# Latent attention stage: order of loads, head maps made on chip, and a new order of ropes, values, context and masks

## The chip, the cores and the metric

One Trainium2 chip, eight cores. Each core computes one batch element of the same program; the cores share nothing but the memory. The metric is the device time of the slowest core, in microseconds, and the time before is the median of three runs.

## The reference

A decoder of four layers on x (8, 128, 128) with a context of the same shape. Each layer is x + attn(norm(x)), x + cross(norm(x), context), x + ffn(norm(x)). The change touches the very first of these twelve stages, an attention whose heads of 8 numbers are lifted into a latent space of 32 numbers:

```python
qkv = x @ c_attn_w.T + c_attn_b            # x: the normalised rows, 16 heads of 8
q_lat = q @ q2l_w.T + q2l_b                # 8 -> 32 per head
k_lat = k @ kv2l_w.T + kv2l_b
v_lat = v @ kv2l_w.T + kv2l_b
q_lat = q_lat * cos + _rotate_half(q_lat) * sin
k_lat = k_lat * cos + _rotate_half(k_lat) * sin
q_for_k = q_lat @ wqk_w.T + wqk_b
att = softmax(where(causal, einsum('bhql,bhkl->bhqk', q_for_k, k_lat) * L ** -0.5, -inf))
y = einsum('bhqk,bhkl->bhql', att, v_lat) @ l2o_w.T + l2o_b
return y.transpose(0, 2, 1, 3).reshape(B, T, C) @ cproj_w.T + cproj_b
```

The other eleven stages (cross attentions, a hinge network, a phase memory, quantised networks, a recurrence, experts) are not touched.

## The kernel before

Each of the five engines has one instruction list; every stage appends its part to each list, and the engines wait for one another by counting semaphores that a first pass of the builder numbers. All orders are written out by hand. `fill(pe, bank, n)` issues n matmuls of zeros into an unused part of PSUM; they compute nothing. `FILLS` says how many stand at each place.

All weights come as packs, tables of 128 rows laid out on the host, one load for each pack and one semaphore for each load (`loaded[...]`). SyncE (SP) issues x, C, the context, R, L0, V0, the row biases and then the packs of the later layers; ScalarE (ACT) issues Q and U ahead of its own work. C holds the 128x128 identity and two small masks; Q the query and key projections and the bias columns; U the value projection and the maps of value and output; R the four rope maps, each already spread block by block over 128x128; L0 the cosine and sine tables; V0 the causal mask, `wqk` and the output projection.

The stage on core 1, in the order of TensorE's list (function `tensor` of `latent_stage`, L701 to L772):

- `fill` with `FILLS["start"]` = 9 matmuls of 512 columns; then a wait for C, and in `ln_tensor` (L238 to L241) a wait for the normalised rows and their transpose through the identity. VectorE copies the result (`xnT`).
- A wait for U, `mixed` (L707, the product of value map and output map), one filler, a wait for Q, then the query projection (L712) and the key projection (L714).
- `joined` (L718, eight instructions), the value map joined with the output map; the value bias as one matmul of 128 rows (L720) and four of 32 rows (L723), all summed in one PSUM column; the wait for the context and its transpose (L726).
- The ropes (L697). Four heads' worth of rows (32) at a time, the query or key rows are multiplied by a rope map: `q_first` and `q_second`, then, when ACT has copied the context, `k_lat` and `k_swap`. One f32 matmul shows as two instructions, so the four ropes are 32 of them.
- Two fillers of 256 columns, the value matmul (L736), the map of the queries through `wqk` (L741).
- Masks. A score bank is started by a matmul that writes the causal mask (`by_key_masks`, L386, for scores by query; `by_key_turned_masks`, L390, for the turned scores by key): three L386, four L390, one L386.
- The scores (L754), the turned scores (L405), the shift by the lowest score of each query (L416), which waits for GpSimd or VectorE to split that number in two (L459, L461), then sums and weighted values (L423, L429), the output (L764 to L771).

VectorE, in order: the layer norm, `xnT`, the key bias (L631), the four rope products with cosine or sine (L639; the third also waits for ACT's copy of the values), their sum (L643), the lowest scores (L471). ACT: one table load, the layer norm's logarithm and exponential (L216, L218), bf16 copies of the identity (L653, L654), `mixed` (L659), the query bias (L661), after the context's transpose `joined`, the value bias and the context (L663 to L667), the values (L670), the bf16 mask (L672), the mapped queries (L675), the exponentials (L447). GpSimd: zero fills of small tables and of five value tables (L682 to L688), the splits, and the key blocks of the next stage (L573, a spread of 128 columns over four slots times a mask of slots).

## Time and profile before

| | us |
|---|---|
| median of three runs (211.75 to 211.94) | 211.86 |
| the profiled execution, whole | 211.83 |
| its span, slowest core (core 1) | 210.0 |
| spans of the other seven cores | 207.3 to 207.9 |
| TensorE busy on core 1 | 193.5 |
| VectorE / ACT / GpSimd busy on core 1 | 99.3 / 83.4 / 28.2 |

The span is the time from the first to the last instruction of one core; the whole time of the execution is 1.83 us longer. A busy TensorE includes fillers. The chain of waits walks back from the last instruction to what released it at each step; positions in it are in microseconds from the start of the span, and can stand up to some tenths behind the start of the same instruction in the timeline, since matmuls overlap. DMA landings are counted from the issue.

### The profile page before, as it was taken

Reading aid. Unit: us, or ns where it says so; the run is one execution under the profiler, and the core shown is the slowest. Engines: PE = TensorE matmul, PEld = TensorE weight load, DVE = VectorE, ACT = ScalarE, POOL = GpSimd, SP = SyncE. Lnnn points to the kernel's source line nnn. Section 1 sums busy time; section 2 is a strip of 40 time slices with the busy share of each in tenths; the row PEclk is TensorE's granted clock in tenths of the full one; section 3 lists DMA queues with packets and bytes.
Section 4 is the critical chain, followed back from the end, with each engine's and each line's share of the span. In section 5 each row is a group of like instructions: output and inputs, shape, how many; then the busy total and the mean of one; then the engine's idle time right before and its main releaser. Section 6 shows DMA issues by size and latency. Waiting matters only on the chain.

```text
span 210.0 us, 5756 instructions; the slowest of 8 cores (207.3 to 210.0 us)
## 1 busy us (share of the span) xinstructions
PE 193.5 (92%) x2497; PEld 102.3 (49%) x2497; DVE 99.3 (47%) x282; ACT 83.4 (40%) x295; POOL 28.2 (13%) x69
## 2 busy tenths in 40 slices
PE   7999989999899889999999999999999998998973
PEld 2748658765375343333334333333574474753431
DVE  2167262646553732600804998000714955337554
ACT  3324434985143373333332333333555441519230
POOL 5002129159220001000001000000300000100000
PEclk9999999999999999999999999999999999999999
DMA  6990000399200000000000000000000000000000
GB/s 115 289 304 38 3 0 3 122 328 350 106 3 0 0 3 0 3 3 3 0 3 5 5 0 3 3 3 0 5 3 0 0 0 3 0 3 0 0 0 14
DMA packets 2191, 9.05 MB, mean 43 GB/s; under 512 B 243, under 2 KB 1267, under 8 KB 1779
## 3 DMA queue, kind: packets, MB, share of 16 engines
q1 hardware_dynamic: 1878, 8.36, 12.3%
q10 hardware_dynamic: 288, 0.33, 0.7%
q8 instruction: 19, 0.31, 0.6%
q14 instruction: 6, 0.05, 0.1%
HBM read 8.63 MB, written 0.07 MB: 41 GB/s over the span
## 4 chain that ended last, share of the span: by engine, by line
PE 79%; DVE 10%; issue 3%; ACT 3%; DMA 2%; POOL 2%; SPq 0%; DVEq 0%; POOLq 0%
PE psum L235 16%; PE psum L1451 14%; PE psum L229 7%; PE psum L416 5%; PE psum L1688 3%; PE psum L423 2%; PE psum L396 2%; DMA weights_C<-in_C 2%; PE psum L429 2%; PE psum L264 1%; DVE lowest L471 1%; PE psum L1698 1%; PE psum L241 1%; PE psum L249 1%; PE psum L1670 1%
## 5 line engine op out<-in xcount | busy, mean ns | idle before, releaser
L235 PE MATMUL psum<-zeros 128*32 128x320 bf16 x250 | 54.0, 297 | 0.0
L1430 ACT ACTIVATE scratch<-psum 128x1 f32<-128x1 f32 x128 | 21.9, 171 | 48.1 <-PE psum L1451 47.5
L1451 PEld LDWEIGHTS psum<-scratch,weights_L 128*32 128x32 f32 x1016 | 20.0, 108 | 43.1 <-ACT scratch L1430 42.5
L229 PE MATMUL psum<-zeros 128*128 128x512 bf16 x132 | 35.8, 399 | 1.0 <-DVE zeros L621 1.0
L1451 PE MATMUL psum<-scratch,weights_L 128*32 128x1 f32 x1016 | 30.8, 180 | 2.0
L229 PEld LDWEIGHTS psum<-zeros 128*128 128x128 bf16 x132 | 12.9, 104 | 14.7 <-issue 3.5
L447 ACT ACTIVATE probs<-psum 128x512 f32<-128x512 f32 x20 | 11.0, 597 | 18.9 <-PE psum L416 18.9
L185 ACT ACT_TABLE_LOAD x12 | 15.4, 1283 | 1.8 <-PEq L1970 1.6
L235 PEld LDWEIGHTS psum<-zeros 128*32 128x32 bf16 x250 | 15.5, 96 | 0.0
L471 DVE TENSOR_REDUCE lowest<-psum 128x4 f32<-128x512 f32 x20 | 12.5, 682 | 5.9 <-PE psum L396 4.1
L416 PE MATMUL psum<-minus,lowest 128*128 128x128 bf16 x160 | 11.0, 220 | 1.4 <-POOL lowest L461 1.4
L573 POOL TENSOR_TENSOR key_blocks_L<-keysT_L,weights_C 128x512 f32<-128x512 f32 x4 | 4.2, 1039 | 49.7 <-DVE keysT_L L560 29.6
L416 PEld LDWEIGHTS psum<-minus,lowest 128*128 128x128 bf16 x160 | 9.0, 98 | 3.4 <-POOL lowest L461 2.3
L459 POOL CAST lowest<-lowest 128x4 bf16<-128x4 f32 x15 | 2.8, 188 | 50.9 <-DVE lowest L471 49.7
L216 ACT ACTIVATE log_var<-moments,ln_eps 128x1 f32<-128x1 f32 x11 | 3.2, 294 | 15.5 <-DVE moments L201 15.1
L423 PE MATMUL psum<-probs,sum_blocks 128*32 128x128 f32 x160 | 8.2, 276 | 0.0
L1688 PE MATMUL psum<-weights_M,normedT_padded 128*128 128x512 f32 x16 | 7.4, 604 | 0.0
L340 ACT ACTIVATE probs<-psum,lowest 128x128 f32<-128x128 f32 x16 | 5.6, 378 | 3.4 <-DVE lowest L354 3.4
L922 DVE COPY raw_qT<-psum 128x120 f32<-128x120 f32 x1 | 0.3, 282 | 13.3 <-PE psum L899 13.3
L486 DVE TENSOR_TENSOR resultT<-psum,inversesT 128x128 f32<-128x128 f32 x4 | 1.2, 292 | 10.9 <-ACT inversesT L481 10.9
L205 DVE TENSOR_SCALAR normed<-psum,moments,rstd 128x128 f32<-128x128 f32 x9 | 3.7, 409 | 4.5 <-ACT rstd L218 4.5
L199 DVE BATCH_NORM_STATS2 stats<-psum 128x6 f32<-128x128 f32 x9 | 2.7, 299 | 6.4 <-PE psum L884 2.3
(412 smaller groups left out, 292.6 us busy)
## 6 DMA issues: line engine op xcount, KB each, us to landing
weights_L<-in_L SPq DMA_DIRECT2D x1, 2369.0 KB, 10.8
weights_M<-in_M SPq DMA_DIRECT2D x1, 2248.0 KB, 16.6
weights_X<-in_X SPq DMA_DIRECT2D x1, 1089.0 KB, 11.3
weights_L<-in_L SPq DMA_DIRECT2D x1, 613.0 KB, 8.3
weights_X<-in_X SPq DMA_DIRECT2D x1, 463.0 KB, 7.5
weights_L<-in_L SPq DMA_DIRECT2D x1, 448.0 KB, 11.7
weights_R<-in_R SPq DMA_DIRECT2D x1, 256.0 KB, 5.3
weights_U<-in_U ACTq DMA_DIRECT2D x1, 192.5 KB, 4.5
```

Of the source, the lines that this page charges most:

```text
L185: act.preload_act_table_set(name)
L229: pe.matmul(target, zeros16[:], over_slots(zeros16[:])[:, 0:target.shape[-1] // T], start=True, stop=True)
L235: pe.matmul(psum[32 * j:32 * j + 32, n, 0:5 * 64], zeros16[:, 0:32], zeros16[:, 0:64].unsqueeze(1).broadcast_to([128, 5, 64]), start=True, ...
L340: last = act.activation(probs[:, g, j], score_bank(g, j), ACT.Exp, bias=lowest[:, h:h + 1], scale=-1.0, accum_out=sums[:, h:h + 1])
L396: pe.matmul(bank(g), query[part], keys[part].rearrange("p j k -> p (j k)"), start=not filled, stop=True, skip_group_check=True).then_inc(p ...
L416: last = pe.matmul(scores_of(g)[:, j], lowest16[:, part, h:h + 1].broadcast_to([128, T]), minus16[:], start=False, stop=part == 1, skip_gr ...
L423: last = pe.matmul(psum[LAT * j:LAT * j + LAT, 2, 0:128], sum_blocks[:, LAT * g:LAT * g + LAT], probs[:, g, j], start=first, stop=g == ROU ...
L447: act.activation(probs[:, g].rearrange("p j k -> p (j k)"), bank(TURNED[g]), ACT.Exp, scale=-1.0).then_inc(act_done, A.step(f"{s}.exp{g}"))
L471: vec.tensor_reduce(lowest[:, SLOTS * g:SLOTS * g + SLOTS], slots(bank(g)), AXIS_X, ALU.min).then_inc(vec_done, V.step(f"{s}.lowest{g}"))
L1430: act.activation(states[:, t:t + 1], bank(2)[:, t:t + 1], ACT.Tanh).then_inc(state_made, 1)
L1451: last = pe.matmul(psum[32 * j:32 * j + 32, 2, t:t + 1], W("L2", "wh", 32 * j, 32), states[:, t - 1:t], start=False, stop=True, skip_group ...
L1688: pe.matmul(hidden_bank(e), normedT, W("M2", "experts", e * 2 * EH, 2 * EH), start=False, stop=True).then_inc(pe_done, P.step(f"{s}.hidden ...
```

## The change

It touches the stage `latent_stage`, the packs, and one helper:

- C keeps only the identity and is issued first on ACT, then U (its `l2o` 32 columns instead of 128), then R. Q goes to SP, behind x; L0, V0, then the context follow. R now holds two compact maps of 64 columns, and the two small masks that C had.
- GpSimd spreads the compact maps over the heads with two masked products into `head_maps`, after two of the four zero fills of the context's value tables; the two other fills come behind. The ropes read `head_maps`.
- The first half of the value bias is four matmuls of 32 columns ahead of the transposed rows, taken by ACT (`bias_first`); the second half is added there later. The key projection goes ahead of the query projection.
- The value matmul stands between query ropes and key ropes, followed by three fillers; the key ropes wait for ACT's value copy.
- The context's transpose stands behind the first three masks, ACT's copy of it behind the mapped queries.
- Of the four turned masks, two stand behind the scores, the two others are added to their banks right ahead of their shifts (`late_mask`).
- One start filler fewer, one rope filler more.

```diff
-    "C": [("identity", 128), ("slot", SLOTS), ("less", 2)],
+    "C": [("identity", 128)],
-    "U": [("lat_k", 128), ("l2o", ROUNDS * LAT), ("wv", D), ("v_b", 1)],
-    "R": [("q_first", 128), ("q_second", 128), ("k_lat", 128), ("k_swap", 128)],
+    "U": [("lat_k", 128), ("l2o", LAT), ("wv", D), ("v_b", 1)],
+    "R": [("q_maps", 2 * LAT), ("k_maps", 2 * LAT), ("slot", SLOTS), ("less", 2)],
-FILLS = dict(turned=1, ropes=2, ..., start=9, ...
+FILLS = dict(turned=1, ropes=3, ..., start=8, ...
             def shift(g):
+                if late_mask is not None and g not in masked:
+                    pe.matmul(bank(TURNED[g]), late_mask[:], over_slots(ident16[:]), start=False, stop=False,
+                              skip_group_check=True)
             def scalar(act):
-                act.dma_start(weights["Q"][:], packs["Q"]).then_inc(loaded["Q"], 16)
+                act.dma_start(weights["C"][:], packs["C"]).then_inc(loaded["C"], 16)
                 act.dma_start(weights["U"][:], packs["U"]).then_inc(loaded["U"], 16)
+                act.dma_start(weights["R"][:], packs["R"]).then_inc(loaded["R"], 16)
...
                 act.copy(mixed, mixed_bank).then_inc(act_done, A.step(f"{s}.mixed"))
+                act.wait_ge(pe_done, P.after(f"{s}.bias_first"))
+                act.activation(bias_first, bias_bank, ACT.Identity, bias=W("Q", "l2o_b")).then_inc(
+                    act_done, A.step(f"{s}.bias_first"))
...
-                act.wait_ge(pe_done, P.after("contextT"))
+                act.wait_ge(pe_done, P.after(f"{s}.bias"))
                 act.copy(joined.rearrange("p (g c) -> p g c", g=ROUNDS), joined_banks).then_inc(
                     act_done, A.step(f"{s}.joined"))
-                act.activation(value_bias, bias_bank, ACT.Identity, bias=W("Q", "l2o_b")).then_inc(
+                act.activation(value_bias, bias_bank, ACT.Identity, bias=bias_first).then_inc(
                     act_done, A.step(f"{s}.value_bias"))
-                act.copy(contextT[:], context_bank).then_inc(act_done, A.step("contextT"))
...
                     act_done, A.step(f"{s}.q_map"))
+                act.wait_ge(pe_done, P.after("contextT"))
+                act.copy(contextT[:], context_bank).then_inc(act_done, A.step("contextT"))
             def gpsimd(pool):
-                for p in packs_with_context:
+                for p in packs_with_context[:2]:
+                    pool.memset(values[p][:], 0.0)
+                pool.wait_ge(loaded["R"], 16)
+                pool.tensor_tensor(
+                    head_maps[:, 0:256].rearrange("p (j m l) -> p j m l", j=SLOTS, m=2),
+                    W("R", "q_maps").rearrange("p (m l) -> p m l", m=2).unsqueeze(1).broadcast_to([128, SLOTS, 2, LAT]),
+                    slot_mask.unsqueeze(2).unsqueeze(3).broadcast_to([128, SLOTS, 2, LAT]), ALU.mult).then_inc(
+                    pool_done, G.step(f"{s}.q_maps"))
+                pool.tensor_tensor(
+                    head_maps[:, 256:512]...
+                    pool_done, G.step(f"{s}.k_maps"))
+                for p in packs_with_context[2:]:
                     last = pool.memset(values[p][:], 0.0)
             def tensor(pe):
...
+                for g in range(ROUNDS):
+                    last = pe.matmul(bias_bank[part], W("U", "l2o"), W("Q", "k_lat_b"), start=True, stop=True, ...)
+                last.then_inc(pe_done, P.step(f"{s}.bias_first"))
+                fill(pe, bank(7), FILLS["turned"])
                 pe.wait_ge(vec_done, V.after(f"{s}.xnT"))
+                pe.matmul(k_bank, W("Q", "wk"), normedT, start=True, stop=True).then_inc(pe_done, P.step(f"{s}.k"))
                 pe.matmul(first_q_bank, W("Q", "wq"), normedT, start=True, stop=True).then_inc(
                     pe_done, P.step(f"{s}.q"))
-                pe.matmul(k_bank, W("Q", "wk"), normedT, start=True, stop=True).then_inc(pe_done, P.step(f"{s}.k"))
-                pe.wait_ge(act_done, A.after(f"{s}.mixed"))
+                pe.wait_ge(act_done, A.after(f"{s}.bias_first"))
...
-                pe.matmul(bias_bank, W("U", "l2o"), W("Q", "k_lat_b"), start=True, stop=False, skip_group_check=True)
...
-                pe.wait_ge(loaded["ctx"], 16)
-                pe.transpose(context_bank, context[:], ident).then_inc(pe_done, P.step("contextT"))
                 pe.wait_ge(vec_done, V.after(f"{s}.k"))
-                pe.wait_ge(loaded["R"], 16)
+                pe.wait_ge(pool_done, G.after(f"{s}.q_maps"))
                 pe.wait_ge(act_done, A.after(f"{s}.q"))
                 rope(pe, "q_first")
                 rope(pe, "q_second")
-                pe.wait_ge(act_done, A.after("contextT"))
+                pe.wait_ge(act_done, A.after(f"{s}.value_bias"))
+                pe.matmul(value_bank, normedT, joined, start=True, stop=True, skip_group_check=True).then_inc(
+                    pe_done, P.step(f"{s}.v"))
+                fill(pe, bank(6)[:, 256:512], FILLS["ropes"])
+                pe.wait_ge(pool_done, G.after(f"{s}.k_maps"))
+                pe.wait_ge(act_done, A.after(f"{s}.v"))
                 rope(pe, "k_lat")
                 rope(pe, "k_swap")
-                fill(pe, bank(6)[:, 256:512], FILLS["ropes"])
-                pe.matmul(value_bank, normedT, joined, start=True, stop=True, skip_group_check=True).then_inc(
-                    pe_done, P.step(f"{s}.v"))
...
                 pe.wait_ge(vec_done, V.after(f"{s}.k_swap"))
-                by_key_turned_masks(pe, causal16, range(ROUNDS))
+                pe.wait_ge(loaded["ctx"], 16)
+                pe.transpose(context_bank, context[:], ident).then_inc(pe_done, P.step("contextT"))
...
+                by_key_turned_masks(pe, causal16, (0, 1))
+                pe.wait_ge(act_done, A.after("contextT"))
...
-                by_key_tensor(pe, s, latent(q_map), latent(k_lat), values["self"], True)
+                by_key_tensor(pe, s, latent(q_map), latent(k_lat), values["self"], (0, 1), causal16)
...
             def _(sync):
                 sync.dma_start(residual[:], x_dram).then_inc(loaded["x"], 16)
-                sync.dma_start(weights["C"][:], packs["C"]).then_inc(loaded["C"], 16)
-                sync.dma_start(context[:], ctx_dram).then_inc(loaded["ctx"], 16)
-                sync.dma_start(weights["R"][:], packs["R"]).then_inc(loaded["R"], 16)
+                sync.dma_start(weights["Q"][:], packs["Q"]).then_inc(loaded["Q"], 16)
                 sync.dma_start(weights["L0"][:], packs["L0"]).then_inc(loaded["L0"], 16)
                 sync.dma_start(weights["V0"][:], packs["V0"]).then_inc(loaded["V0"], 16)
+                sync.dma_start(context[:], ctx_dram).then_inc(loaded["ctx"], 16)
```

The bank of the context's transpose and the column of the value bias move to other PSUM banks, and the host's tables follow the new packs.

## Rows read from the trace of the kernel before

**Rows 1.** Cores: span and mean granted clock of each core.
```profile
core 1: 210.0 us, clock 1.000
...
core 4: 207.9 us, clock 1.000
...
core 6: 207.5 us, clock 1.000
```

**Rows 2.** Chain of waits, core 1: start, us, what (engine, tile, line).
```profile
6.06 0.32 PE psum L707 x2
6.38 0.43 PE psum L229
...
8.31 0.52 PE psum L720 x2
8.83 0.21 PE psum L723 x8
9.03 0.41 PE psum L726
9.44 2.02 PE psum L697 x32
11.46 0.54 PE psum L229 x2
12.00 0.43 PE psum L736 x2
12.43 1.39 PE psum L741 x4
13.82 0.75 PE psum L386 x3
14.57 0.86 PE psum L390 x4
15.44 0.22 PE psum L386
15.65 1.14 PE psum L754 x32
```

**Rows 3.** Chain of waits, core 6.
```profile
7.76 0.70 PE psum L697 x16
...
13.03 1.14 PE psum L754 x32
```

**Rows 4.** Timeline, core 1: start, us, engine, line, operation, [idle before <- releaser].
```profile
0.97 4.02 PE L229 MATMUL psum<-zeros 128*128 128x512 bf16 x9 [0.97 <-DVE zeros L621]
...
1.15 0.45 ACTq L650 DMA_DIRECT2D weights_U<-in_U  x1
...
4.26 0.34 DVE L205 TENSOR_SCALAR normed<-residual,moments,rstd 128x128 f32<-128x128 f32 x1 [0.60 <-ACT rstd L218]
...
5.59 0.47 PE L241 MATMUL psum<-weights_C,normed 128*128 128x128 f32 x1 [0.59 <-DMA weights_C<-in_C]
...
12.83 1.41 DVE L639 SCALAR_TENSOR_TENSOR scratch<-psum,weights_Q,weights_L 128x512 f32<-128x512 f32 x2 [0.68 <-ACT values_self L670]
...
18.05 2.29 PE L416 MATMUL psum<-minus,lowest 128*128 128x128 bf16 x32 [0.40 <-POOL lowest L461]
```

**Rows 5.** Timeline, core 2: the start fillers.
```profile
0.97 3.40 PE L229 MATMUL psum<-zeros 128*128 128x512 bf16 x9 [0.97 <-DVE zeros L621]
```

**Rows 6.** DMA issues of cores 1, 0 and 5, in this order: queue, KB, us to landing.
```profile
weights_U<-in_U ACTq DMA_DIRECT2D x1, 192.5 KB, 4.5
...
weights_Q<-in_Q ACTq DMA_DIRECT2D x1, 132.0 KB, 2.6
...
weights_U<-in_U ACTq DMA_DIRECT2D x1, 192.5 KB, 3.8
...
context<-in_ctx SPq DMA_DIRECT2D x1, 64.0 KB, 4.9
```

**Rows 7.** Line L573, core 1: GpSimd's masked spread of 128x512, ns min/median/max.
```profile
L573 POOL TENSOR_TENSOR key_blocks_L<-keysT_L,weights_C x4: 1038/1039/1039, 24.2 to 113.6; 128x512 f32<-128x512 f32 x4
```

50 lines of the change are left out of this document (29 added, 21 removed).

## The prediction

> **What bounds the kernel now.** I read the cores first, then the chain of waits of the slowest one through the first attention stage, then the same chain on a core of usual length, then the timeline and the landings of the loads. The metric is the slowest core, and here that is core 1 alone: 210.0 us, where the next longest has 207.9 [rows 1]. The profiled execution took 211.83 us, 1.83 us more than that span, and the median of the runs shown is 211.86 us, so a sum made against 211.83 stands for the median as well.
>
> Where does core 1 lose its 2.1 us? In the stage that is changed. Its first score matmul (L754) stands at 15.65 us in its chain; on core 6, whose span is 2.5 us shorter [rows 1], it stands at 13.03 us [rows 2, 3], so nearly the whole difference lies ahead of it. Two things make the difference. The identity (pack C) lands late: the layer norm's transpose (L241) waits for it until 5.59 us, although the normalised rows are ready at 4.26 + 0.34 = 4.60 us, and TensorE stands idle 0.59 us [rows 4]. And TensorE stays slow: a filler of 512 columns takes 0.43 us on core 1 (1.2 columns per ns, the lower of its two levels, 1.2 GHz), a mask of 512 columns takes 0.86/4 = 0.215 us at 14.57 us (the upper level, 2.4 GHz), and half of the 32 rope matmuls takes 1.01 us where core 6 needs 0.70 us [rows 2, 3]. The granted clock reads 1.000 throughout [rows 1], so only durations show the level. Core 2 already passes to the upper level inside the nine start fillers (3.40 us against 4.02 us on core 1) [rows 4, 5]; core 1 does so only near 13.8 us, in the map matmuls L741 or the masks behind them [rows 2]. From 5.59 us to 15.65 us core 1's chain is TensorE without a hole, so what leaves TensorE's order there leaves the time, as long as no load or other engine takes its place.
>
> **The change part by part, on core 1.** "Before" times are chain positions in [rows 2].
>
> 1. Loads. C moves from second on SP to first on ACT, where Q landed 2.6 us after its issue [rows 6]: C is there by about 3.3 us, and the transpose starts when the rows are ready, 4.65 us, ending at 5.1. Then TensorE needs U, and now Q too, which takes C's old place as second on SP. The two second loads were C and U, 67 + 192.5 KB (a column of a pack is 0.5 KB); they become Q and U, 132 + 144.5 KB (U has 289 columns instead of 385), 17 KB more; but the first pair shrinks from x and Q, 196 KB, to x and C, 128 KB. U, issued at 1.15 us [rows 4], landed 4.5 us later on core 1 (5.65 us) and 3.8 us later on core 0 (4.95 us); the slowest landing of a like place is the context on core 5, 4.9 us, which would give 6.05 us [rows 6]. I take 5.4 us, between the rows of U, and keep 4.95 to 6.05 us. ACT issues one more load (C, U, R instead of Q, U), 0.45 us by U's row, while it has nothing but its table load to do; the layer norm's first ACT step comes only after the statistics.
>
> C's queue is the place where the Trainium skill speaks against the change. DMA: Bandwidth & Descriptors, section Issuing engines are not separate DMA queues, says that loads started from several engines interleave on the same 16 DMA engines, and that this saves only issue time. By that C would gain only the 0.45 us of one issue, the transpose would start near 5.14 us, end near 5.61 us, 0.21 us behind U's 5.4 us, and the sum below would give 211.0 us. I keep 4.65 us, since a load in exactly that place landed at 3.3 us.
>
> 2. From U to the ropes. Mixed 0.32 us (L707), the four new bias matmuls as eight halves of 32 columns like L723, 0.21 us, one filler 0.43 us: the first projection starts at 5.4 + 0.32 + 0.21 + 0.43 = 6.36 us instead of 6.38 + 0.43 = 6.81 us, 0.45 us earlier. Behind the projections and the joined weights, L720 (0.52 us) is gone and the context's transpose (L726, 0.41 us) is moved away [rows 2]. The ropes start 0.45 + 0.52 + 0.41 = 1.38 us earlier, at 8.06 us.
>
> 3. Does GpSimd deliver in time? The ropes newly wait for q_maps, a masked spread of 128x256. GpSimd's nearest row is the masked spread of 128x512, 1039 ns [rows 7]; half of that and a fixed part gives some 0.6 us, bounds 0.5 to 1.04 us. R shrinks from 256 to 67 KB and becomes third on ACT, issued behind U at 1.15 + 0.45 = 1.6 us; with the context's 4.9 us, the slowest third load that I have [rows 6], it lands by 6.5 us and q_maps stands by 7.1 to 7.6 us. On core 1 that hides under the projections by at least 0.4 us; on a fast core, whose ropes could start near 6.9 us, it may show. k_maps and the two last zero fills queue behind on GpSimd; k_maps has two more microseconds. If R came later than 7.0 us, this cover would be gone and every late tenth would count. These GpSimd steps cost nothing in the sum.
>
> 4. Ropes, values, keys. Query ropes 8.06 to 9.07 us (half of 2.02). Then the value matmul 0.43 us and three fillers of 0.27 us, under which ACT takes the values; then the key ropes 1.01 us, to 11.32 us. Before, the map started at 12.43 us; now it starts behind the key ropes, 1.11 us earlier. VectorE's key steps no longer wait for the value copy, which held them to 12.83 us [rows 4]; they start near 11.5 us, and with 1.41 us for the two products and half of that for the sum they end at 13.6 us.
>
> 5. Before the scores. Map 1.39 us, three masks 0.75 us. The four turned masks (0.86 us) leave, the context's transpose comes in (0.12 to 0.41 us, by L726 as upper end; I take 0.25), mask 0 stays. With each piece at its old speed the scores start at 11.32 + 1.39 + 0.75 + 0.25 + 0.22 = 13.93 us. If the rise of the clock instead stays near 13.8 us, three masks cost 1.29 instead of 0.75 us and the scores start at 14.47 us. I take the middle, 14.20 us: 1.45 us before 15.65 us. VectorE's 13.6 us is not in the way.
>
> 6. Behind the scores the masks come back. Two turned masks stand between scores and turned scores, 0.43 us, in the 0.40 us for which TensorE waited for the lowest score on GpSimd [rows 4]: cost 0.03 us. The two others stand inside the shifts, 0.43 us, on a stretch of TensorE that feeds the sums directly; bounds 0 (under GpSimd's splitting of the next lowest) and 0.43 us. I take 0.35 us. Sum 0.38 us. The other four engines have no part in what follows.
>
> Sum: -1.45 + 0.38 = -1.07 us, 211.83 - 1.07 = 210.76 us, or 210.8. Bounds: landing 4.95 or 6.05 us (0.45 less, 0.65 more), clock ±0.27 us, late masks 0.35 less or 0.08 more. Not all ends fall together, so the own range of this case is 210.0 to 211.4 us.
>
> **The rivals.**
>
> No late core. Core 1's rise follows on an idle TensorE. The change takes the 0.59 us wait away and puts 0.52 + 0.41 = 0.93 us less of small matmuls ahead of the ropes. If every core then rises early, the time is that of the next longest core, 207.9 + 1.83 = 209.7 us [rows 1], less that core's own gain. On core 6 the ropes' start falls from 7.76 to about 6.9 us, the scores gain 0.86 - 0.25 = 0.6 us more as the turned masks go and the context comes, 0.4 us is given back: 1.0 us, so 208.7 us. Against it: there is one start filler fewer, and TensorE still waits for U from 5.1 to 5.4 us. The Trainium skill, TensorE: Matmul & The Clock Gate, Part 1, calls the throttled state the default which activity releases; by that rule fewer holes speak for this rival, and core 1 against core 2 bears it out only in part, since their fillers were the same.
>
> The gain is eaten by the loads. U or Q lands at 6.05 us, the ropes lose 0.65 us, and the clock's rise stays at 13.8 us (0.27 us): 210.76 + 0.92 = 211.7 us, no change. For it: C's place was the slowest on core 1. It decides when the later of U and Q comes after about 5.8 us. Also here falls a GpSimd that serves the ropes only after 9 us, the change not doing what it says.
>
> Slower: the rise comes later than the scores. The hole before U falls where the start fillers used to be, and the small matmuls keep the lower level. Then the 32 score matmuls (1.14 us) and the 32 turned ones of the same shape run like the ropes on core 1 against core 6, 2.02 against 1.40 us for 32 [rows 2, 3]: +0.5 us each; the two turned masks cost 0.43 us more. With the 0.27 us for the masks ahead that is 1.7 us: 212.5 us. It decides when no rise has come by about 15.5 us. Against it: behind the ropes there is a long dense stretch (map, masks), in which core 1 rose.
>
> **How the numbers follow.** Forecast 210.8 us: 0.62. No late core, 208.7 us: 0.18. Eaten by the loads, 211.7 us: 0.10. Later rise, 212.5 us: 0.10. A measurement of this kernel tells about 0.2% (0.42 us) from no change, so the first two are faster (0.80), the third is the same (0.10), the last slower (0.10). The range runs from 208.5 to 212.0 us and leaves out the last case and the low side of the second.
>
> **What would show it.** On the slowest core: the transpose near 4.65 us and released by the rows, not by C; the first projection near 6.4 us; query ropes near 8.1 us, not released by GpSimd; key steps on VectorE released by the key ropes; scores near 14.2 us; no idle time ahead of the shifts; one filler-wide mask more in each of the two last shifts. I am wrong if the ropes wait for GpSimd or R, if the first projection does not move because U or Q is the new C, or if the spans of the eight cores no longer hold one that stands 2 us apart (then the second rival, or the last where several stand apart).

## The result, and the profile after

The changed kernel takes 212.7 us (median of 20 runs) against 211.9 us for the kernel before on the same chip; the ratio is 1.0051 with an interval of 1.0033 to 1.0069. It is slower by half a per cent. Comparisons and the medians of the table below leave disturbed runs out.

The profiled execution took 213.58 us, one of the longer ones: its slowest core, 211.7 us, stands 0.8 us above the slowest core of a median run (210.9 us). The cores come first (span, mean granted clock):

```profile
core 0: 209.9 us, clock 0.982
core 1: 209.8 us, clock 1.000
core 2: 209.0 us, clock 0.992
core 3: 210.3 us, clock 0.981
...
core 5: 209.8 us, clock 1.000
core 6: 211.7 us, clock 0.997
core 7: 210.0 us, clock 0.981
```

Before, one core stood at 210.0 us and the next at 207.9 us [rows 1]. Now seven stand between 209.0 and 210.3 us, and one at 211.7 us. So the loss is not one core's bad luck: the usual core has become as long as the late one was. The granted clock is a second sign, as three cores show 0.98; but cores 1 and 5 are as long at 1.000, so the mean clock finds only some of the cores that are slow.

**The slowest core.** Its chain of waits through the stage (start, us, what):

```profile
1.15 5.24 DMA weights_U<-in_U
...
6.43 0.64 PE psum L733 x2
...
7.83 0.43 PE psum L743 x2
...
9.47 1.17 PE psum L723 x16
10.64 0.72 PE psum L762 x2
...
12.01 1.17 PE psum L723 x16
13.18 1.91 PE psum L772 x4
15.08 1.26 PE psum L386 x3
...
16.67 1.10 PE psum L786 x32
```

The chain begins with a transfer: U, which lands at 6.39 us. The first projection (L743) starts at 7.83 us, where L712 stood at 6.81 us; the ropes (L723) at 9.47 us, where they stood at 9.44 us [rows 2]. What the change took out of TensorE's order is there, but U's landing ate it. Behind the ropes every piece still goes at 1.2 GHz: 16 rope matmuls take 1.17 us, the map 1.91 us, three masks 1.26 us, where the masks took 0.75 us on core 1 before. The rise comes only behind these masks; the scores run fast (1.10 us for 32), but start at 16.67 us, 1.02 us later than before.

The idle time ahead of U, and that ahead of the ropes, stand in the timelines. Core 6 of the changed kernel (start, us, engine, line, operation, idle before and its releaser):

```profile
4.62 0.45 PE L241 MATMUL psum<-weights_C,normed 128*128 128x128 f32 x1
6.43 0.64 PE L733 MATMUL psum<-weights_U 128*128 128x32 f32 x2 [1.37 <-DMA weights_U<-in_U]
```

The transpose no longer waits for the identity on any core (on cores 1 and 5 it waits 0.21 and 0.50 us for the normalised rows). The hole of 0.59 us ahead of it [rows 4] is gone, and one of 1.37 us stands behind it. That one is there on all eight cores, 0.44 us at the least. The DMA issues of this core (KB, us to landing) tell why:

```profile
weights_U<-in_U ACTq DMA_DIRECT2D x1, 144.5 KB, 5.2
weights_Q<-in_Q SPq DMA_DIRECT2D x1, 132.0 KB, 4.5
weights_R<-in_R ACTq DMA_DIRECT2D x1, 67.0 KB, 5.9
weights_C<-in_C ACTq DMA_DIRECT2D x1, 64.0 KB, 2.4
```

Over the eight cores C came down from 3.3 to 4.4 us to 2.3 to 2.9 us. U, though it is 48 KB smaller, went from 3.8 to 4.5 us to 4.1 to 5.2 us, Q from 2.4 to 3.2 us to 2.8 to 4.6 us, and R, a quarter of its old size, from 4.9 to 5.3 us to 5.2 to 6.1 us. C won, and the others paid; e1_old_loads below puts the order back and sees U and Q earlier again. The Trainium skill (DMA: Bandwidth & Descriptors, Issuing engines are not separate DMA queues) says that loads of several engines share the same DMA engines, and that another issuing engine saves only the issue time. The trace agrees in that what one load gained another lost: on core 1 C went from 4.4 to 2.6 us and Q from 2.6 to 4.3 us. C gained 1.8 us there, four times the 0.45 us of one issue, but it also moved to the first place of its queue, and no run here tells the two apart.

**A core that had risen.** Core 0, timeline of TensorE:

```profile
4.47 0.30 PE L241 MATMUL psum<-weights_C,normed 128*128 128x128 f32 x1
5.30 0.41 PE L733 MATMUL psum<-weights_U 128*128 128x32 f32 x2 [0.53 <-DMA weights_U<-in_U]
...
7.66 1.24 PE L723 MATMUL psum<-scratch 32*128 32x128 f32 x16 [0.50 <-ACT small L677]
...
11.37 1.98 PE L772 MATMUL psum<-scratch,weights_V 128*64 128x512 f32 x4
```

and the same core in windows (window, its us, then busy us and count of PE, PEld, DVE, ACT and POOL, granted clock, DMA share, GB/s):

```profile
6.00:7.00 1.00, 1.00 (x20) 0.81 (x20) 0.35 (x1) 0.53 (x2) 0.05 (x1) 1.00 1.27 365
7.00:8.00 1.00, 0.50 (x12) 0.45 (x16) 0.00 (x0) 0.48 (x3) 1.00 (x2) 0.84 0.81 232
8.00:9.00 1.00, 1.00 (x17) 0.78 (x14) 0.00 (x0) 0.00 (x0) 1.00 (x3) 0.50 0.94 267
...
12.00:14.00 2.00, 2.00 (x6) 0.28 (x3) 1.61 (x3) 0.61 (x1) 0.00 (x0) 0.50 0.99 309
14.00:15.00 1.00, 1.00 (x8) 0.39 (x6) 0.00 (x0) 0.24 (x2) 0.00 (x0) 0.75 0.83 266
```

This core had risen inside the start fillers, as its transpose of 0.30 us shows. Then it stands idle twice, 0.53 us for U and 0.50 us ahead of the ropes, and the granted clock goes to 0.50 until 14 us. Ropes, values, map and masks run at 1.2 GHz, and the scores start at 15.0 us, where core 6 of the kernel before had them at 13.03 us [rows 3]. Cores 3 and 7 do the same, core 2 for a shorter time. The view puts the hole ahead of core 0's ropes down to a ScalarE step (L677), but the query ropes do not wait for that step. They wait for GpSimd's query maps, which ended at 7.56 us, 0.10 us before the ropes start. On core 3 the view names GpSimd itself, first its own row, then TensorE's:

```profile
7.82 0.61 POOL L704 TENSOR_TENSOR scratch<-weights_R 128x256 f32<-128x256 f32 x1 [5.17 <-DMA weights_R<-in_R]
...
8.54 1.24 PE L723 MATMUL psum<-scratch 32*128 32x128 f32 x16 [1.27 <-POOL scratch L704]
```

**Behind the scores.** Core 6's chain goes on so:

```profile
17.77 0.54 PE psum L390 x2
18.31 1.10 PE psum L405 x32
19.41 1.00 PE psum L419 x16
...
21.08 0.22 PE psum L410
21.29 0.45 PE psum L419 x8
21.74 0.34 PE psum L426 x5
```

From the scores to the weighing it is 21.74 - 16.67 = 5.07 us. On core 1 of the kernel before, the weighing began at 20.34 us, 4.69 us behind its scores:

```profile
18.05 2.29 PE psum L416 x32
20.34 0.36 PE psum L423 x8
```

The difference is 0.38 us, and nothing is idle ahead of the shifts (L419). Of it, 0.34 us stand between the scores and the shifts (19.41 - 16.67 = 2.74 us, before 18.05 - 15.65 = 2.40 us), where the first two masks (L390) take 0.54 us, and 0.04 us in the shifts with their late masks (21.74 - 19.41 = 2.33 us, before 2.29 us).

### The profile page after: what moved, and what is told of

It reads as the page before. It is cut to its first block, busy times and chain, and to the rows that moved or that the text cites. A ratio compares the mean times of both kernels' runs of the same rounds, so it can differ in the third digit from the quotient of the medians.

```text
span 211.7 us, 5770 instructions; the slowest of 8 cores (209.0 to 211.7 us)
## 1 busy us (share of the span) xinstructions
PE 194.1 (92%) x2501; PEld 102.4 (48%) x2503; DVE 99.3 (47%) x282; ACT 83.7 (40%) x296; POOL 29.3 (14%) x71
## 4 chain that ended last, share of the span: by engine, by line
PE 79%; DVE 10%; issue 3%; ACT 3%; DMA 2%; POOL 1%; ACTq 0%; DVEq 0%; POOLq 0%
PE psum L235 16%; PE psum L1485 14%; PE psum L229 7%; PE psum L419 4%; PE psum L1722 3%; DMA weights_U<-in_U 2%; PE psum L426 2%; PE psum L396 2%; PE psum L432 2%; PE psum L264 1%; PE psum L1732 1%; PE psum L723 1%; PE psum L249 1%; PE psum L405 1%; DVE lowest L474 1%
## 5 line engine op out<-in xcount | busy, mean ns | idle before, releaser
L229 PE MATMUL psum<-zeros 128*128 128x512 bf16 (+1 forms) x132 | 35.6, 398 | 1.5 <-DVE zeros L628 1.0
L419 PE MATMUL psum<-minus,lowest 128*128 128x128 bf16 x160 | 11.0, 220 | 1.0 <-POOL lowest L464 1.0
L576 POOL TENSOR_TENSOR key_blocks_L<-keysT_L,weights_R 128x512 f32<-128x512 f32 x4 | 4.2, 1039 | 50.0 <-DVE keysT_L L563 29.6
L419 PEld LDWEIGHTS psum<-minus,lowest 128*128 128x128 bf16 x160 | 9.1, 98 | 2.8 <-POOL lowest L464 1.6
L956 DVE COPY raw_qT<-psum 128x120 f32<-128x120 f32 x1 | 0.3, 283 | 13.3 <-PE psum L933 13.3
L459 POOL TENSOR_SCALAR lowest<-lowest,rstd_wide 128x4 f32<-128x4 f32 x3 | 0.9, 298 | 35.4 <-DVE lowest L474 35.4
```

Source lines behind the costliest of these rows:

```text
L229: pe.matmul(target, zeros16[:], over_slots(zeros16[:])[:, 0:target.shape[-1] // T], start=True, stop=True)
L419: last = pe.matmul(scores_of(g)[:, j], lowest16[:, part, h:h + 1].broadcast_to([128, T]), minus16[:], start=False, stop=part == 1, skip_gr ...
```

## The experiments

The theory: three edits open holes in TensorE's work (eight start fillers instead of nine, U landing late, query ropes waiting for R and GpSimd), and it is the clock in or after these holes that costs the time: a core that has not risen stays at 1.2 GHz, a core that has risen falls back. The rivals: the loads cost by themselves, GpSimd's spread costs, or the new order of work costs. The expectations call the theory A; in the first four it names only the two waits, not the missing start filler.

In the table, "typical" is the median span over all cores of all runs, and "late" is how many of the eight cores lie above 209.2 us in one run, on average. "Bridge" means fillers of 512 columns ahead of the wait for U and ahead of the query ropes. The time is a median, while the ratio, given by its interval, lies near that of the means, so that a few long runs weigh in it (e4, e7). Times of different batches are not to be compared with each other; the ratios are.

| kernel | loads | start | bridge U, ropes | us | ratio to before | typical | late |
|---|---|---|---|---|---|---|---|
| changed | new | 8 | 0, 0 | 212.70 | 1.0033 to 1.0069 | 210.0 | 6.7 |
| e1 | old | 8 | 0, 0 | 211.87 | 0.9994 to 1.0048 | 208.45 | 3.6 |
| e2, maps loaded | new | 8 | 0, 0 | 212.56 | 1.0024 to 1.0072 | 210.0 | 6.2 |
| e3, maps loaded | old | 8 | 0, 0 | 211.79 | 0.9985 to 1.0025 | 209.4 | 4.4 |
| e4 | new | 8 | 3, 3 | 211.07 | 0.9961 to 1.0042 | 208.1 | 0.4 |
| e5 | old | 9 | 2, 2 | 209.76 | 0.9915 to 0.9983 | 207.5 | 0 |
| e6, maps loaded | old | 9 | 2, 2 | 210.74 | 0.9936 to 0.9992 | 207.5 | 0.1 |
| e7 | new | 8 | 3, 0 | 210.75 | 0.9961 to 1.0041 | 207.6 | 0.6 |
| e8 | new | 8 | 0, 3 | 214.12 | 1.0096 to 1.0153 | 210.55 | 4.8 |
| e9 | old | 9 | 0, 0 | 211.85 | 0.9958 to 1.0019 | 207.4 | 1.8 |
| e10 = before | old | 11 | 0, 0 | 210.45 | 0.9911 to 0.9957 | 208.0 | 0.3 |
| e11 = before | old | 6 | 0, 0 | 212.46 | 1.0002 to 1.0051 | 209.8 | 6.4 |
| e12 = e5, masks early | old | 9 | 2, 2 | 210.50 | 0.9916 to 0.9972 | 207.7 | 0.2 |
| e13 | old | 11 | 0, 2 | 209.85 | 0.9905 to 0.9962 | 207.45 | 0 |
| e14 = e10 | old | 11 | 0, 0 | 210.08 | 0.9919 to 0.9977 | 207.8 | 0.1 |

The kernel before, in the batches of e1 to e4, e5 to e8, e9 to e12 and e13 to e14: 212.05, 211.02, 212.10 and 211.71 us, typical 208.1, 207.7, 208.1 and 207.8 us, late 1.6, 0.7, 1.8 and 0.8.

**e1_old_loads**: only the order of the loads goes back.

```diff
 act:
-C, U, R
+Q, U
 sync:
-x, Q, L0, V0, context
+x, C, context, R, L0, V0
```

> The changed kernel with only the order of the loads put back (Q, U on ACT; x, C, context, R, L0, V0 on SP); packs, GpSimd's spread and the new order of work stay. Theory A (the two new waits of TensorE, for U and for q_maps, keep or throw its clock at the lower level): U comes no later than 4.6 us after issue and Q well before it, so the first wait shrinks, but R goes fourth on SP and q_maps comes later, near 8.2 us; cores that rise early fall again, typical core 209.5 to 210.5 us, time 212 to 213 us. Rival B (the order of the loads alone is the loss, through U and Q): the typical core returns to 207.6 us or less and the time to 210 to 211.5 us. Rival C (the new order of matmuls and the late masks cost it): no change, 212.7 us, with U earlier all the same.

Measured: between theory A and rival B. Most of what was lost in the typical core came back (208.45 us, against 210.0 us changed and 208.1 us before), and no gain over the kernel before. U landed 2.8 to 4.6 us after its issue instead of 4.1 to 5.2 us, Q 2.5 to 3.4 us instead of 2.8 to 4.6 us. So the order of loads is a large part of the cause, and not all of it: four cores of the profiled run (0, 1, 4 and 5) still fell to a granted clock of 0.50. Cores 2, 3 and 6, which rose early and stayed up, ended at 206.8 to 207.0 us, below every core of the kernel before (207.3 us at the least).

**e2_no_spread**: R holds the maps ready spread, and GpSimd makes none.

```diff
-"R": [("q_maps", 2 * LAT), ("k_maps", 2 * LAT), ...],
+"R": [("q_first", 128), ("q_second", 128), ("k_lat", 128), ("k_swap", 128), ...],
-pe.wait_ge(pool_done, G.after(f"{s}.q_maps"))
+pe.wait_ge(loaded["R"], 16)
```

> The changed kernel with the four rope maps loaded ready spread (R 259 KB instead of 67 KB) and no spread on GpSimd; R stays third on ACT, all else as changed. Theory A: the ropes wait for R itself; if 259 KB lands less than 0.7 us later than 67 KB did (5.9 us after issue), the ropes start earlier than now and the time falls by up to 0.5 us; if later, it rises. Rival B (GpSimd's spread is what loses the time): ropes at 7.5 us or sooner, typical core back to 208 us, time under 211.5 us. Rival C: no change, 212.7 us.

Measured: as slow as the changed kernel, typical 210.0 us, as rival C has it. Taking GpSimd's 0.61 us out brings nothing back; on cores that have risen, the ropes then wait for R itself, 259 KB in the same place, which lands 6.1 to 7.3 us after its issue. Core 4 of this run, timeline:

```profile
8.04 0.73 PE L713 MATMUL psum<-scratch,weights_R 32*128 32x128 f32 x16 [1.30 <-DMA weights_R<-in_R]
```

It had no wait for U, and one of 1.30 us here; its granted clock was 0.71 from 8 to 10 us and 0.50 from 10 to 12 us. One hole is enough, if it is long.

**e3_order_alone**: both together, so that only the order of work (with eight start fillers) is new.

```diff
 both diffs of e1_old_loads and e2_no_spread
```

> Loads in the old order and rope maps loaded ready spread; what stays of the change is the order of work alone (bias split, key projection first, values ahead of key ropes, context and masks late, fillers 8 and 3), with C and U small. Theory A: TensorE waits only for C as before, the clock rises on most cores before the ropes and stays: typical core 207 to 207.6 us, time 210.5 to 211.5 us, at or below the kernel before. Rival C (the order of work and the late masks cost it): the cores stay at 209 us or more and the time at 212.5 us or more.

Measured: no difference from the kernel before in time, and a typical core at 209.4 us, where theory A had 207 to 207.6 us, since it took the wait for C to be the only one. The new order alone still has holes: on cores 2 and 4 the ropes waited 1.06 and 1.16 us for R and the clock fell behind that, as in e2_no_spread. The old order had the context's transpose and L720 in that place, 0.93 us of work for TensorE [rows 2].

**e4_bridge**: the changed kernel, with work that changes nothing put into both holes.

```diff
+fill(pe, bank(1), 3)
 pe.wait_ge(loaded["U"], 16)
...
+fill(pe, bank(1), 3)
 pe.wait_ge(pool_done, G.after(f"{s}.q_maps"))
```

> The changed kernel with three fillers of 512 columns more ahead of the wait for U and three more ahead of the query ropes, so that TensorE works through both waits. Theory A: the clock rises on nearly all cores by 7 us and no core's granted clock falls to 0.5 between 7 and 14 us; the map takes 1.1 us instead of 1.9 us; typical core 208 to 209 us, time 210 to 211.5 us. Rival D (the waits themselves are the loss and the clock only follows): the fillers take nothing away, typical core 209.9 us or more, time 212.7 to 213.5 us.

Measured: in the profiled run the granted clock is 1.00 in every window up to 18 us on every core, and the three fillers ahead of the ropes take 0.82 us on all eight, the time of the upper level (1.46 us at the lower one, e8_bridge_ropes below). The scores start at 12.7 to 13.3 us, in the changed kernel at 14.0 to 16.6 us. All eight spans lie between 207.6 and 208.3 us, and the typical core went from 210.0 to 208.1 us. Work was only added, and 1.9 us went away, so the waits are not what costs, but the clock that goes with them. The loads are as late as in the changed kernel (U 4.65 us after its issue in the median of the cores, there 4.55 us; R 5.3 to 6.2 us). The time still does not tell from the kernel before: some runs hold a single core at 209 us or above.

**e5_old_loads_bridge** and **e6_order_bridge**: the same cure on e1_old_loads and e3_order_alone, with nine start fillers.

```diff
-start=8
+start=9
+fill(pe, bank(1), 2)
 pe.wait_ge(loaded["U"], 16)
...
+fill(pe, bank(1), 2)
 (the wait for the query ropes)
```

> Order of loads put back, as in the run e1_old_loads, nine start fillers as before, and two fillers of 512 columns ahead of the wait for U and two ahead of the query ropes. Theory A (the changed kernel loses by the holes that late transfers tear into TensorE's work, and by the clock that falls in them): no granted clock under 0.95 between 5 and 14 us on most cores, a typical core at 206.5 to 207.3 us (e1_old_loads: 208.45 over its runs), and the time at 209.5 to 210.5 us, or up to 211.5 if one late core stays. Rival B (the clock falls for a reason outside this stage's holes, such as the transfers themselves or which core it is): cores still fall to 0.50, typical core 208 to 208.5, time 211.5 to 212. Rival C (the fillers cost what they save): no fall, but typical core at 207.5 or above, time 211 or above.

> The new order of the work alone (loads as before, rope maps loaded ready spread) with nine start fillers and the same two bridges of two fillers. Theory A: no fall of the clock, typical core 206.5 to 207.5 us (without the bridges, e3_order_alone: 209.4), time 209.5 to 210.5, the same as e5_old_loads_bridge within 0.5 us, as spreading the maps on GpSimd would then be worth nothing. Rival D (the smaller R is worth something by itself): e5_old_loads_bridge is ahead of this by 0.5 us or more, with ropes here waiting on R by 0.5 us or more on most cores. Rival B: typical core stays above 209, time 211.5 to 212.

Measured: both beat the kernel before, and e5_old_loads_bridge has no core above 209.2 us in ten runs. Its typical core, 207.5 us, lies a little above the range that theory A gave, and the time of e6_order_bridge, 210.74 us, a little above its own. Its slowest profiled core (core 4, 208.0 us), chain of waits:

```profile
0.97 4.02 PE psum L229 x9
4.99 0.29 PE psum L241
5.28 0.85 PE psum L229 x2
6.13 0.17 PE psum L733 x2
...
12.91 1.10 PE psum L787 x32
```

It is TensorE up to the scores at 12.91 us, but for two pieces of 0.12 and 0.11 us, although this core, too, ran all nine start fillers at 1.2 GHz (4.02 us). It rose by the end of the bridge ahead of U, behind which the mixed matmul (L733) takes 0.17 us. Between the two runs typical cores are equal (207.5 us) and the intervals overlap. The medians of the times lie 0.98 us apart, more than the 0.5 us of rival D, but the means only 0.44 us, and on no profiled core of e6_order_bridge do the ropes wait for R, which rival D needs. So spreading the maps on GpSimd is worth nothing that these runs can tell, and rival D is not borne out.

**e7_bridge_u** and **e8_bridge_ropes**: one bridge each.

```diff
 e7: of e4_bridge, only the fill ahead of loaded["U"]
 e8: of e4_bridge, only the fill ahead of q_maps
```

> The changed kernel with three fillers ahead of the wait for U alone; the ropes still wait for the maps with an idle TensorE. If the hole at U is what keeps or throws the clock: typical core 208 to 208.5 us as with both bridges (208.1), mean granted clock under 0.985 on under a tenth of the cores. If the hole at the ropes throws it: typical core 209.5 to 210, low clock on a third of the cores or more, falls that begin after 7.5 us. If both do: between, 208.7 to 209.5.

> The changed kernel with three fillers ahead of the query ropes alone; the wait for U is idle. If the hole at the ropes throws the clock: typical core 208 to 208.5 us, mean granted clock under 0.985 on under a tenth of the cores. If the hole at U does it: typical core 209.5 to 210, with cores that rise only after 13 us or fall before 7.5 us. If both do: between, 208.7 to 209.5, and the late cores of the changed kernel (rise at 13.5 us and later) stay.

Measured: the hole at U decides for the typical core. With it filled, that core has 207.6 us and none of the cores a mean clock under 0.985, even where the ropes still wait. Core 0 of e7_bridge_u, timeline:

```profile
7.65 0.73 PE L723 MATMUL psum<-scratch 32*128 32x128 f32 x16 [0.59 <-ACT small L677]
```

and its window from 8 to 10 us, with the columns of core 0 above:

```profile
8.00:10.00 2.00, 1.84 (x36) 1.26 (x29) 1.41 (x2) 0.46 (x2) 1.09 (x3) 1.00 0.97 291
```

It stood idle 0.59 us, a little longer than core 0 of the changed kernel in the same place, and did not fall. So the second hole alone, at this length, did no harm here; on core 0 of the changed kernel it stood behind a first one. No length can be read from that as a limit: core 3 of e1_old_loads waited 0.25 and 0.63 us in two holes and stayed up. With only the ropes' hole filled the kernel is worse than with none. Core 6 of e8_bridge_ropes:

```profile
5.99 0.63 PE L733 MATMUL psum<-weights_U 128*128 128x32 f32 x2 [1.05 <-DMA weights_U<-in_U]
...
8.96 1.46 PE L229 MATMUL psum<-zeros 128*128 128x512 bf16 x3
```

This core waits 1.05 us for U and does not rise, so the three fillers take 1.46 us and put the ropes at 10.35 us; nothing was waiting there to be covered. Five of eight cores did so in the profiled run, one of them (core 5) after a wait of only 0.21 us for U. Fewer cores fell (13% of them have a mean clock under 0.985, against 38% in the changed kernel), but the late ones stay: two holes, two kinds of harm.

**e9_old_loads_start9**: e1_old_loads with the ninth start filler back, no bridge.

```diff
-start=8
+start=9
```

> The run e1_old_loads (new order of work, GpSimd's spread, order of loads as before) with nine start fillers instead of eight and no bridge. If the hole ahead of the transposes, which the missing ninth filler widens by 0.43 us, is what made cores of e1_old_loads fall or rise late: typical core at 207.5 us or under (e1_old_loads 208.45, with both bridges and nine fillers 207.5), mean granted clock under 0.985 on under a twentieth of the cores, time 209.7 to 210.7. If the holes behind the transposes (at U and at the ropes) did it: as e1_old_loads, typical core 208.2 to 208.7, time 211.4 to 212.

Measured: both expectations are half right. The typical core is at 207.4 us, but 1.8 cores of eight are late in a run, as many as with the kernel before, and the time is the same. Core 3, late at 209.7 us, has a hole ahead of the transpose:

```profile
5.58 0.45 PE L241 MATMUL psum<-weights_C,normed 128*128 128x128 f32 x1 [0.59 <-DVE normed L205]
```

That hole is not all that makes a core late: core 6 of this run is late too (209.6 us), and its TensorE was idle for only 0.04 us between 1 and 10 us.

**e10_before_start11** and **e11_before_start6**: the same hole in the kernel before, filled and widened.

```diff
 e10: start=9 -> start=11
 e11: start=9 -> start=6
```

> The kernel before with eleven start fillers instead of nine, which fills its one hole, ahead of the transposes (0.59 us on the profiled core 1). Theory A (late cores come from that hole): the cores at 209 us and above go, the slowest core stands at 207.9 to 208.3, and the time is about 210 to 210.6 in every run, without the runs at 211.7 to 212.4. Rival B (a core is late for another reason): the kernel's times stay spread over 210.2 to 212.4 as before. By theory A the old loads with bridges (209.76) stay about 0.5 us ahead of this, which is the gain of the new order of work.

> The kernel before with six start fillers instead of nine: nothing but a hole of about 1.3 us more, or less where C is early, ahead of the transposes. Work taken away, none added. Theory A: most cores then stay at or fall to the low clock, typical core 209.5 to 210.5 us (before 207.7 to 208.1), time 212 to 213.5. Rival B: the fillers do nothing that the end depends on, typical core and time as before within 0.3 us.

Measured: in the main as theory A has it. Two fillers more take the late cores from 1.8 to 0.3 in a run, and the kernel before gains 0.4 to 0.9%; no run of twelve is above 211.5 us, though five are above the 210.6 us that the expectation gave. Its last clause missed: e5_old_loads_bridge (ratio 0.9949) is not ahead of this kernel (0.9934). Three fillers less, nothing but work taken away, put the typical core at 209.8 us and 6.4 of eight cores above 209.2 us, near the 210.0 us and 6.7 of the changed kernel, though fewer cores fall (10% have a mean clock under 0.985). The time rises by 0.02 to 0.5% only; 1.8 late cores in a run set it before, too. Core 7 of e11_before_start6, timeline and windows:

```profile
0.97 2.74 PE L229 MATMUL psum<-zeros 128*128 128x512 bf16 x6 [0.97 <-DVE zeros L621]
4.67 0.30 PE L241 MATMUL psum<-weights_C,normed 128*128 128x128 f32 x1 [0.95 <-DVE normed L205]
```

```profile
4.00:6.00 2.00, 1.22 (x8) 0.90 (x8) 0.64 (x2) 0.99 (x6) 0.00 (x0) 1.00 0.52 120
6.00:8.00 2.00, 2.00 (x41) 1.56 (x39) 0.35 (x1) 0.89 (x4) 0.00 (x0) 0.90 1.11 262
8.00:9.00 1.00, 1.00 (x16) 0.83 (x16) 0.75 (x2) 0.00 (x0) 0.00 (x0) 0.50 0.82 246
```

Its six fillers ran at the lower level (2.74 us, as on all eight cores), TensorE stood idle 0.95 us, and the transpose behind that hole already ran at the upper one (0.30 us). It was busy without a hole from 6 us on, and fell all the same: the price of the missing work is paid later than the hole.

**e12_masks_early**: e5_old_loads_bridge with all four turned masks ahead of the turned scores.

```diff
-by_key_turned_masks(pe, causal16, (0, 1))
 pe.wait_ge(act_done, A.after("contextT"))
+by_key_turned_masks(pe, causal16, range(ROUNDS))
...
-values["self"], (0, 1), causal16)
+values["self"], range(ROUNDS))
```

> The run e5_old_loads_bridge with all four turned masks written at once ahead of the turned scores, and none late behind the shifts' wait. By the rows, TensorE is busy from the scores to the weighing in e5_old_loads_bridge, so where the masks stand there is worth nothing: two masks of 0.27 us go ahead of the scores and two of 0.22 us leave the shifts, time within 0.3 us of e5_old_loads_bridge (209.76). Rival: the late masks cover a wait for the row maxima, and the shifts then show idle time; no more than 0.2 us of difference either. Second rival: the late masks cost what the prediction put on them, and this is 0.3 us ahead.

Measured: the ratio's interval is nearly that of e5_old_loads_bridge, 0.9916 to 0.9972 against 0.9915 to 0.9983. At which of the two places behind the scores the masks stand is worth nothing that these runs can tell. Their move from ahead of the scores to behind them is not tested by this run.

**e13_new_order_start11** beside **e14_before_start11_again**: the new and the old order of work with the same eleven start fillers, on one chip. The new order keeps its small packs, GpSimd's spread and two fillers ahead of the ropes.

```diff
 e13: e1_old_loads, start=8 -> start=11, and
+fill(pe, bank(1), 2)
 pe.wait_ge(pool_done, G.after(f"{s}.q_maps"))
...
 e14: e10_before_start11 once more
```

> The new order of work with the loads as before and GpSimd's spread (e1_old_loads), eleven start fillers, two fillers ahead of the query ropes, no bridge at U. Beside e14_before_start11_again, which is the order of before with the same eleven start fillers, on the same chip. If the new order of work is worth what the prediction's sum gives it with the clock left out (1.07 us): typical core about 1 us below that of e14, time about 209.4 against 210.4. If the two fillers and the wait for U eat a part: 0.3 to 0.7 us. If the new order is worth nothing once the clock is out of it: within 0.2 us.

> The kernel of e10_before_start11 once more, as the other side of the pair on the same chip: 210.2 to 210.7 us, ahead of the kernel before by 0.4 to 0.8%, typical core 207.8 to 208.1.

Measured: typical 207.45 against 207.80 us, time 209.85 against 210.08 us, intervals overlapping; the ratio of e10_before_start11 is repeated (0.9948, there 0.9934). With the clock out of it, the new order of work, its two fillers included, is worth 0.2 to 0.35 us, or nothing that the time can tell. The chains of core 0 show where it comes from: both kernels start the map at 10.86 us, so what the new order took out ahead of the map gains nothing there; the scores start at 13.11 against 13.78 us, as the turned masks have left, and the weighing at 18.18 against 18.46 us, as they come back. The better part of the 0.5 to 0.7% that either gains over the kernel before comes from the fillers.

## Why the prediction was wrong

It said faster, 210.8 us, and the kernel is slower, 212.7 us, above the end of its range.

- **Step 1, loads: half right, and the half that failed decided.** The transpose goes at 4.47 to 5.07 us on the eight cores, at 4.62 us on core 6, where 4.65 us was forecast. But the forecast let U land at 5.4 us, 6.05 us at the latest, from rows of a kernel in which the transfers beside it were other ones. It landed at 5.25 to 6.39 us; on core 6 the mixed matmul starts 1.03 us later than the sum had it. "U or Q is the new C" was on the list of what would make the prediction wrong, and it came.
- **Step 2, from U to the ropes: right in kind, mis-sized.** From the mixed matmul to the ropes core 6 needs 9.47 - 6.43 = 3.04 us, where 2.66 us was forecast and core 1 had needed 3.38 us; the mixed matmuls took 0.64 us in the chain instead of 0.32 us.
- **Step 3, GpSimd: wrong in its cover.** R was to land by 6.5 us and lands at 6.9 us on core 0 and 7.8 us on core 3. The spread itself was priced well (0.61 us for 0.6). The text named the bound, 7.0 us, beyond which the cover would be gone; on the cores that had risen it was gone, and the ropes waited 0.50 to 1.27 us. The prediction priced core 1, where a slow TensorE hides GpSimd; of a fast core it said that the wait may show, and put nothing for it into the sum.
- **Step 4, ropes to map: mis-sized.** 13.18 - 9.47 = 3.71 us on core 6 against 3.26 us: the value matmul took 0.72 us instead of 0.43 us, and each half of the ropes 1.17 us instead of 1.01 us.
- **Step 5, the clock: the step that failed.** It assumed a rise at or before 13.8 us and asked only how much the 0.27 us of the masks would move. On core 6 the rise came only behind the three masks ahead of the scores. The scores start 2.47 us later than forecast: 1.41 us were lost by the start of the ropes (1.03 us of them by U, 0.38 us in step 2), 0.45 us in step 4, and 0.61 us here, where map and masks ran at 1.2 GHz. On cores 0, 2, 3 and 7 the clock fell, which no case of the prediction held. Over the cores together both follow from holes, as e4_bridge and e7_bridge_u show by filling them, e8_bridge_ropes by filling the wrong one alone, and e11_before_start6 by opening one; for a single core they do not settle it (see what stays open). A hole was priced at its length; the holes cost a typical core some 2 us (210.0 against 208.1 us in e4_bridge, where U is as late).
- **Step 6, masks behind the scores: the sum right by luck.** 0.38 us was forecast and measured on core 6, but the parts are the other way round. The two masks between scores and turned scores were to cost 0.03 us, hidden in the wait for GpSimd, and cost 0.34 us; the two in the shifts were to cost 0.35 us and cost 0.04 us, near the lower bound that the prediction named.
- **The sum's gain (1.07 us) was too large for the order of work**: 0.2 to 0.35 us between e13_new_order_start11 and e14_before_start11_again.

The rival "Slower" named the place, the hole before U in which the start fillers used to be, and its 212.5 us is near the measured time. That nearness is luck, as its working is not what happened: the scores and turned scores ran at the upper level on core 6 (1.10 us each), and the time was lost ahead of them, on nearly every core. It got 0.10. The trace of before held a reason to give it more: core 1 was late behind a hole of 0.59 us [rows 4], while core 6 had none and rose. It held one against it too: core 2, which had risen inside the fillers [rows 5], stood idle longer and stayed up. Its transpose in that trace:

```profile
5.24 0.33 PE L241 MATMUL psum<-weights_C,normed 128*128 128x128 f32 x1 [0.86 <-DMA weights_C<-in_C]
```

By the Trainium skill (TensorE: Matmul & The Clock Gate, Part 1) the throttled state is the default and activity releases it; the trace agrees, as the fillers of every core begin at 0.43 us each and the scores run at the upper level. The prediction used that sentence for the rival of fewer holes without asking whether the change makes more of them. The Trainium skill tells on the same page (HAM oscillation — how this bites in real kernels) of waits for loads behind which TensorE is throttled again. Core 0 of the changed kernel shows such a fall behind two waits of 0.53 and 0.50 us, the first for a load and the second for maps made from one.

What stays open: the runs show that filled holes make late cores rare and opened ones make them common, but not what decides for a single core. Cores 5 and 6 of e1_old_loads, one after the other, waited alike ahead of the transpose:

```profile
5.48 0.30 PE L241 MATMUL psum<-weights_C,normed 128*128 128x128 f32 x1 [0.92 <-DVE normed L205]
5.50 0.30 PE L241 MATMUL psum<-weights_C,normed 128*128 128x128 f32 x1 [0.93 <-DVE normed L205]
```

Both then ran the same matmuls at the upper level, to the query ropes at 7.53 and 7.45 us. Behind that core 5 fell (0.50 from 8 to 10 us, span 208.1 us) and core 6 did not (1.00, 206.8 us). Open, too, is why single cores stay late in some runs of e4_bridge and e7_bridge_u. The hole ahead of the transpose is a likely place: the kernels with eleven start fillers, or with nine and both bridges (e5, e6, e10, e12, e13, e14), have 0 to 0.3 late cores in a run, those two 0.4 and 0.6. But the six have the old loads too, core 1 of e4_bridge waited 0.82 us there and was not late (208.3 us), and no run with both bridges and more start fillers was made on the new loads.

## What to carry to other kernels

Where TensorE has just been brought to its upper level, or is about to be, count the holes that an edit opens ahead of the next long dense stretch, and on every core, not on the slowest one alone: here about a microsecond of waiting, in one hole or two, cost two. Fillers ahead of each wait for a load are cheap insurance at the upper level and dear at the lower one (0.82 us against 1.46 us for three), so fill the first hole first. A load that is put ahead of others moves their landings too, so price the transfer that comes second, not the one that is moved.

## What the runs showed of the hardware that was not expected

- The lower level of TensorE's clock has two faces in a profile. A core that has never risen shows a granted clock of 1.00 and fillers of 0.43 us for 512 columns; a core that has risen and fallen shows 0.50. The mean clock of a core (1.000 for core 1 at 209.8 us) finds only the second kind.
- The fall can come after the hole, while TensorE is busy: on core 7 of e11_before_start6 the granted clock is 1.00 from 4 to 6 us, where the idle time is, 0.90 from 6 to 8 us and 0.50 from 8 us, with no idle time since 6 us. That core had risen by the end of a hole: fillers at the lower level ahead of it, the transpose at the upper one behind it.
- Taking matmuls away made a kernel slower (e11_before_start6) and adding them made the same kernel faster (e10_before_start11), by 0.26% and 0.66%; the edit under study moved the time by 0.51%.
- A transfer of 144.5 KB landed later than one of 192.5 KB in the same place of the same queue, with other loads beside it (U, 4.1 to 5.2 us against 3.8 to 4.5 us).
